# A delta-rule attention layer with a gated side branch: ScalarE's queue issues transfers that SyncE's queue issued

### Which function is being tuned?

```python
xn = layernorm(x)                                  # x: 4 x 512 x 256
q, k, v = split(silu(causal_dwconv(xn @ qkv_w.T, conv_w)))   # 16 heads of q, 4 of k and v, 128 wide
q = l2norm(q) * 128 ** -0.5;  k = l2norm(k)        # k and v serve 4 heads each
alpha = exp(log_sigmoid(xn @ gk_w.T) / 16);  beta = sigmoid(xn @ b_w.T)
def step(S, q_t, k_t, v_t, a_t, b_t):              # over 512 positions, each head
    S = S * a_t
    delta = (v_t - k_t @ S) * b_t
    S = S + outer(k_t, delta)
    return S, q_t @ S
o = rmsnorm(o) * out_norm_w * silu(xn @ g_w.T)
s = o @ o_w.T
w = lambda a: clip(round(a / (mean(abs(a)) + 1e-8)), -1, 1)
g = silu((sigmoid(xn @ w(w1).T) * (xn @ w(w2).T)) @ w(w3).T)
return x + s * g
```

### Which lines change?

ScalarE issues five kinds of transfers, each right behind one of its own stages of the task: the weights of the next task's keys and values behind P1, the gate weights behind P5, the next task's taps behind H5, the next task's query weights behind the tanh of G3, and the next task's row parts behind the exponential of QR3. The row parts become two transfers where they were six; their rows lie in another order in HX, and a constant mask follows that. SyncE keeps the first loads, the block transfers, the inverses and the output weights, which now stand ahead of the store of the inverses. The transfers for a seventeenth task, which nothing used, are gone.

```diff
@@ -370,8 +370,28 @@
             ks=3, rr=3, y=4, ye=4, o=4, oe=4, su=3, s=3, kh=3, o2=4, sr=4, fx=1, nf=1, fs=4, otp=4, ot=4,
             outp=4, acc=4).items()}
         C["outp"].start = 1
-        for name, per in dict(wkv=1, wq=1, wg=1, cl=1, wol=1, rowl=6, dgw=4, dgr=1, eye=1, tuw=1, ur=8).items():
+        for name, per in dict(wkv=1, wq=1, wg=1, cl=1, wol=1, rowl=2, dgw=4, dgr=1, eye=1, tuw=1, ur=8).items():
             C[name] = Count(sem(name + "_dma"), per, 16)
+
+        def weights(eng, n, name, lo, hi):
+            wait(eng, C["proj"], n - 1, 2 if lo == 0 else NT)
+            eng.dma_start(wt[:, lo:hi], wa[n % NG, :, lo:hi]).then_inc(C[name].sem, 16)
+
+        def gate_weights(eng, n):
+            wait(eng, C["proj"], n, 6)
+            eng.dma_start(wt[:, 2:6], wa[n % NG, :, 6:NT]).then_inc(C["wg"].sem, 16)
+
+        def taps(eng, n):
+            wait(eng, C["conv"], n - 1, 18)
+            eng.dma_start(cwt[:], cw[n % NG]).then_inc(C["cl"].sem, 16)
+
+        def row_parts(eng, n):
+            wait(eng, C["ep"], n - 1, 4)
+            wait(eng, C["qrp"], n - 1, 3)
+            eng.dma_start(GX[0:3].rearrange("p c (h t) -> p (c h) t", h=HG),
+                          rows[16 * n:16 * n + 16].rearrange("r a t -> a r t")).then_inc(C["rowl"].sem, 16)
+            eng.dma_start(HX[3:15], rows[256 + 16 * n:272 + 16 * n].rearrange("(c h) a t -> (h a) c t", h=HG)
+                          ).then_inc(C["rowl"].sem, 16)
 
         def bank(name):
             return banks[RING_AT[name] % BANKS]
@@ -467,7 +487,7 @@
                     mm.then_inc(C["sqp"].sem, 1)
 
                 def exponent(n, p, c):
-                    wait(pe, C["rowl"], n, 6)
+                    wait(pe, C["rowl"], n, 2)
                     wait_bank(pe, f"E{c}", n)
                     b = bank(f"E{c}")
                     pe.matmul(b[:, :], idb[:, :], cau[:, :].unsqueeze(1).to_broadcast([P, HG, P]), start=True, stop=False)
@@ -631,6 +651,10 @@
                     act.copy(xr[t % 2][:, :], bank(f"P{t}")[:, :])
                     act.activation(cacc[t % 2][:, :], bank(f"P{t}")[:, :], ACT.Identity,
                                    scale=cwt[:, t, 3:4]).then_inc(C["raw"].sem, 1)
+                    if t == 1 and n < NI - 1:
+                        weights(act, n + 1, "wkv", 0, 2)
+                    if t == 5:
+                        gate_weights(act, n)
 
                 def silu_tanh(n, p, t):
                     wait(act, C["conv"], n, 3 * t + 3)
@@ -638,6 +662,8 @@
                     if t < 2:
                         wait(act, C["gate"], n - 1, HG)
                     act.activation(th[t % 2][:, :], cacc[t % 2][:, :], ACT.Tanh, scale=0.5).then_inc(C["th"].sem, 1)
+                    if t == 5 and n < NI - 1:
+                        taps(act, n + 1)
 
                 def gate_tanh(n, p, h):
                     wait(act, C["proj"], n, 7 + h)
@@ -646,6 +672,8 @@
                     else:
                         wait(act, C["gate"], n, h - 1)
                     act.activation(th[h % 2][:, :], bank(f"G{h}")[:, :], ACT.Tanh, scale=0.5).then_inc(C["th"].sem, 1)
+                    if h == 3 and n < NI - 1:
+                        weights(act, n + 1, "wq", 2, 6)
 
                 def gram_scaled(n, p, _):
                     wait(act, C["kn_"], n, 1)
@@ -676,6 +704,8 @@
                     wait(act, C["bp"], n, 4)
                     wait(act, C["qt"], n, c - 1)
                     act.activation(gr[:, :], bank(f"QR{c}")[:, :], ACT.Exp).then_inc(C["eq"].sem, 1)
+                    if c == 3 and n < NI - 1:
+                        row_parts(act, n + 1)
 
                 def lc(n, p, c):
                     wait(act, C["x32"], n, c + 1)
@@ -1054,33 +1084,9 @@
 
             @block.sync
             def _(sp):
-                def weights(n, name, lo, hi):
-                    wait(sp, C["proj"], n - 1, 2 if lo == 0 else NT)
-                    sp.dma_start(wt[:, lo:hi], wa[bass.ds(n % NG, 1), :, lo:hi].rearrange("a p t k o -> (a p) t k o")
-                                 ).then_inc(C[name].sem, 16)
-
-                def gate_weights(n):
-                    wait(sp, C["proj"], n, 6)
-                    sp.dma_start(wt[:, 2:6], wa[bass.ds(n % NG, 1), :, 6:NT].rearrange("a p t k o -> (a p) t k o")
-                                 ).then_inc(C["wg"].sem, 16)
-
-                def taps(n):
-                    wait(sp, C["conv"], n - 1, 18)
-                    sp.dma_start(cwt[:], cw[bass.ds(n % NG, 1)].rearrange("a p t i -> (a p) t i")).then_inc(C["cl"].sem, 16)
-
-                def row_parts(n):
-                    wait(sp, C["ep"], n - 1, 4)
-                    wait(sp, C["qrp"], n - 1, 3)
-                    i = n % NI
-                    for a in range(3):
-                        g = rows[bass.ds(i * 16, 16), a, :].rearrange("(o r) t -> o r t", o=1)
-                        sp.dma_start(GX[a:a + 1].rearrange("p c (h t) -> p (c h) t", h=HG), g).then_inc(C["rowl"].sem, 16)
-                        h = rows[bass.ds(256 + i * 16, 16), a, :].rearrange("(c h) t -> h c t", h=HG)
-                        sp.dma_start(HX[3 + 4 * a:7 + 4 * a], h).then_inc(C["rowl"].sem, 16)
-
                 def out_weights(n):
                     wait(sp, C["outp"], n - 1, 4)
-                    sp.dma_start(wot[:], wo[bass.ds(n % NG, 1)].rearrange("a p h d -> (a p) h d")).then_inc(C["wol"].sem, 16)
+                    sp.dma_start(wot[:], wo[n % NG]).then_inc(C["wol"].sem, 16)
 
                 def blocks_out(n, p):
                     wait(sp, C["bp"], n, 4)
@@ -1109,38 +1115,21 @@
                             src = tri_d.rearrange("(b u q) r t -> b q r u t", b=4, q=2)[b, q]
                             sp.dma_start(dst, src).then_inc(C["ur"].sem, 16)
 
-                def body(k, p):
-                    n, q = k + 1, (p + 1) % 2
-                    weights(n + 1, "wkv", 0, 2)
-                    first = isinstance(k, int) and k == -1
-                    if first:
-                        gate_weights(n)
-                    blocks_out(n, q)
-                    if not first:
-                        gate_weights(n)
-                    taps(n + 1)
-                    row_parts(n + 1)
-                    weights(n + 1, "wq", 2, 6)
-                    store_inverses(n)
-                    place_inverses(n, q)
-
-                weights(0, "wkv", 0, 2)
-                taps(0)
-                weights(0, "wq", 2, 6)
+                weights(sp, 0, "wkv", 0, 2)
+                taps(sp, 0)
+                weights(sp, 0, "wq", 2, 6)
                 out_weights(0)
                 for q in range(4):
                     sp.wait_ge(s_split, 5)
                     sp.dma_start(rows[q * P:(q + 1) * P], rowp[:, q]).then_inc(s_rows, 16)
                 sp.wait_ge(s_rows, 64)
-                row_parts(0)
-                body(-1, 1)
-                body(0, 0)
-                for n in range(1, NI - 1):
-                    body(n, n % 2)
-                    out_weights(n)
-
-                for name, m in (("wkv", 1), ("wq", 1), ("cl", 1), ("rowl", 6)):
-                    wait(sp, C[name], NI, m)
+                row_parts(sp, 0)
+                for n in range(NI):
+                    blocks_out(n, n % 2)
+                    if n >= 2:
+                        out_weights(n - 1)
+                    store_inverses(n)
+                    place_inverses(n, n % 2)
 
                 wait(sp, C["o"], NI - 2, 4)
                 wait(sp, C["y"], NI - 2, 4)
@@ -1247,7 +1236,7 @@
     c[:, C_STR:C_STR + P] = p < t
     c[:, C_CAU:C_CAU + P] = np.where(p <= t, 0.0, -1e30)
     head = np.arange(HG * P)[None, :] // P
-    c[:, C_IND:C_IND + HG * P] = (p >= 3) & (p < 15) & ((p - 3) % HG == head)
+    c[:, C_IND:C_IND + HG * P] = (p >= 3) & (p < 15) & ((p - 3) // 3 == head)
     c[:, C_THREE:C_THREE + P] = p < 3
     c[:, C_ONES:C_ONES + P] = 1.0
     j = np.arange(SEQ)[None, :]
```

### What did one profiled run look like?

One profiled execution on the slowest core, in us unless ns is written; L12 is line 12 of the kernel. 1 busy time (PEld: TensorE's weight loads), 2 busy tenths in 40 slices (PEclk: granted clock), 3 DMA queues, 4 the chain that ended last, 5 costly groups with the idle time before them and its releaser, 6 DMA issues. The chain is left out here.

```text
span 1338.8 us, 21533 instructions
## 1 busy us (share of the span) xinstructions
PE 1192.9 (89%) x7202; PEld 846.8 (63%) x7202; DVE 821.2 (61%) x1622; ACT 615.9 (46%) x1269; POOL 640.6 (48%) x1233
## 2 busy tenths in 40 slices
PE   4676889998999999999999998989898999588898
PEld 3443657675767676667676666767675758375565
DVE  5444657675758575757575757576767675354433
ACT  1333455464646464646463637363636464232111
POOL 4044555555464646373728282828373746350500
PEclk9678999999999999999999999999999999798999
DMA  3011111211212120303030303030312121300111
GB/s 123 21 48 40 49 41 49 56 50 45 60 32 73 30 75 27 79 25 80 18 82 9 85 18 88 17 88 17 74 32 61 44 58 47 113 17 0 36 39 51
DMA packets 99444, 66.82 MB, mean 50 GB/s; under 512 B 76620, under 2 KB 84108, under 8 KB 99340
## 3 DMA queue, kind: packets, MB, share of 16 engines
q1 hardware_dynamic: 99340, 65.50, 18.3%
HBM read 54.60 MB, written 10.88 MB: 49 GB/s over the span
## 5 line engine op out<-in xcount | busy, mean ns | idle before, releaser
L423 PE MATMUL bank<-xnT,wt 128*128 128x512 f32 x640 | 322.2, 633 | 39.8 <-DMA wt<-in_wa 39.8
L768 DVE SCALAR_TENSOR_TENSOR taps<-taps,cwt 128x511 f32<-128x511 f32 (+2 forms) x288 | 231.7, 808 | 62.1 <-ACT taps L632 57.3
L1023 POOL TENSOR_TENSOR blkU<-blkU,blkt 128x126 f32<-128x126 f32 (+22 forms) x496 | 205.6, 415 | 38.9
L1020 POOL TENSOR_TENSOR blkt<-blkU,blkB 128x126 f32<-128x126 f32 (+22 forms) x496 | 192.8, 389 | 60.5 <-DMA blkB<-diag 22.9
L423 PEld LDWEIGHTS bank<-xnT,wt 128*128 128x128 f32 x640 | 120.5, 199 | 152.5 <-issue 102.9
L1049 POOL TENSOR_TENSOR Kh<-Kn,wk 128x512 f32<-128x512 f32 x48 | 49.7, 1050 | 223.6 <-PE bank L584 223.6
L499 PE MATMUL bank<-wot,OT 128*128 128x256 f32 x512 | 122.4, 382 | 0.0
L499 PEld LDWEIGHTS bank<-wot,OT 128*128 128x128 f32 x512 | 94.7, 190 | 25.1 <-issue 13.9
L640 ACT ACTIVATE th<-taps 128x512 f32<-128x512 f32 x96 | 60.5, 631 | 94.0 <-DVE taps L768 94.0
L1029 POOL TENSOR_TENSOR rk<-kx,nhalf 128x4 f32<-128x4 f32 x16 | 22.6, 1412 | 163.0 <-DVE kx L796 163.0
L727 ACT ACTIVATE OB<-OB,fo 128x128 f32<-128x128 f32 x256 | 81.5, 391 | 32.9 <-POOL fo L1042 32.5
(11 more groups left out here) (190 smaller groups left out, 2346.9 us busy)
## 6 DMA issues: line engine op xcount, KB each, us to landing
wt<-in_wa SPq DMA_DIRECT2D x33, 512.0 KB, 3.9
wot<-in_wo SPq DMA_DIRECT2D x16, 512.0 KB, 3.9
blkB<-diag SPq DMA_DIRECT2D x16, 512.0 KB, 3.9
wt<-in_wa SPq DMA_DIRECT2D x17, 256.0 KB, 3.8
diag<-BP SPq DMA_DIRECT2D x64, 64.0 KB, 2.1
blkU<-in_cst SPq DMA_DIRECT2D x16, 256.0 KB, 2.8
tri_d<-blkU SPq DMA_DIRECT2D x16, 256.0 KB, 4.3
U<-tri_d SPq DMA_DIRECT2D x128, 32.0 KB, 2.1
```

The source lines that it names most:

```text
L423: mm = pe.matmul(bank(name)[:, :], wt[:, t if t < 6 else t - 4, kk, :], xnT[:, kk, bass.ds((n // NG) * SEQ, SEQ)], start=(kk == 0), stop=( ...
L768: dve.scalar_tensor_tensor(a[:, d:SEQ], b[:, 0:SEQ - d], cwt[:, t, 3 - d:4 - d], a[:, d:SEQ], ALU.mult, ALU.add).then_inc(C["conv"].sem, 1)
L1020: pool.tensor_tensor(t, col, row, ALU.mult).then_inc(sub.sem, 1)
L1023: pool.tensor_tensor(u, u, t, ALU.subtract).then_inc(sub.sem, 1)
```

### How long did it take before?

| What | Value |
|---|---|
| time, median of 3 runs (lowest, highest) | 1340.64 us (1339.52, 1340.93) |
| profiled execution: time, span | 1340.57 us, 1338.8 us |
| TensorE matmul (PE) busy | 1192.9 us, 89% |
| VectorE (DVE), GpSimd (POOL), ScalarE (ACT) busy | 821.2, 640.6, 615.9 us |
| PE idle ahead of projections, ended by a transfer of wt | 39.8 us, 17 times |
| PE idle ahead of the inverses' first product (Lc), ended by DVE | 17.8 us, 8 times |
| wt transfer of 512 KB, issue to landing | 3.9 us (median) |
| mean granted clock of TensorE | 0.956 of full speed |

### Did it help?

The kernel now needs 4.3% less time.

The changed kernel takes 1282.42 us (median of 4 runs, 1279.68 to 1284.37), the kernel before 1340.43 us beside it: a ratio of 0.9567, with a 95% interval of 0.9547 to 0.9586.

The account below looks back on a forecast made before the run. The prediction took PE to set the pace, its stop at P2 for late query weights the main loss. About 25 us there, 5 from P2's matmuls and perhaps 2 from the inverses gave 1309 us, range 1294 to 1327.

Parts of the forecast that it names:

- The stop at P2 goes: PE's 2.3 us wait per task for late query weights ahead of P2 ends, gaining 1.4 to 2.0 us per task.
- the sum: Forecast total over 15 tasks: about 25 us from P2's wait, 5 us from its matmuls, perhaps 2 us from the inverses.
- The stops of 39.8 us in all: PE's waits ahead of P2 for the query weights, 2.3 us in each task, put at 39.8 us over the run.
- The inverses' earlier store: Inverses no longer stored behind row parts: VectorE waits less for them, PE less ahead of Lc, perhaps 2 us.
- The clock behind the stop: P2's four matmuls took 3.52 us in one task, 1.98 in another; part of this should go, 5 us in all.
- Issues on ScalarE push the copy of P0 by some tenths: Two row issues of about 0.5 us each behind QR3 can delay ScalarE's copy of P0 by some tenths.
- The feared slower kernel: Issues hold ScalarE 1 us or more, placing delays query weights, P0 and RY copies late: about 1350 us; slower, chance 0.05.

### Why was the prediction right in its direction and wrong in its size?

The main cause: before the change two delays, both made by the order of SyncE's queue, held each task; either of them alone keeps it within 1.4 us of its old length, and the change ends both. (A task is counted from QR3, the last of PE's three QR matmuls in it, to the next QR3.) The query weights came late, so PE stopped 2.3 us at P2, the first query projection; and the finished inverses were stored 6.2 us late, behind row transfers and weights that they have nothing to do with. A task fell from 68.84 to 65.80 us and the kernel from 1340.4 to 1282.4. With the change made but the store of the inverses held back to nearly its old place a task took 69.05 us and the kernel 1325.2 us; with the store alone brought forward and the weights left late, 67.52 us and 1313.2 us; with both in a better order on SyncE's own queue, 65.84 us and 1288.1 us.

**The stop at P2 goes, worth 1.4 to 2.0 us at the norm of the keys: right in size, wrong as a gain of the kernel by itself.** The stop was 2.34 us and is gone, and the norm of the keys (SK) begins 1.93 us earlier in a task whose clock held; the rest is lost to the squares that it reads. But the sum took this for 25 us over 15 tasks, as if nothing behind it could hold the task. With the weights early and the store of the inverses held back, PE only waited elsewhere: 1.56 us ahead of Lc, the first product with the inverses, and 0.89 us ahead of OT0, the first transposes of the task's scaled output. The stops of 39.8 us in all were not all at P2 either: those at P2 came to 33.4 us, and two more, of 3.65 and 2.69 us, stood ahead of gate tiles of the first two tasks; these were 9.49 and 3.67 us after the change.

**The inverses' earlier store is worth perhaps 2 us: this is the step that failed.** It looked only at PE's waits ahead of Lc, which were small since the stop at P2 came first and hid them. The chain of the inverses is longer: the placing, four transposes on VectorE, behind them in VectorE's order the input of the output factors, the factors on GpSimd, the scaling on ScalarE, and OT0. Before the change the transposes started 15.36 us after QR3, in a task whose clock fell at P2 as in the next one whose clock held, and both tasks took 68.9 us; after it they started 11.96 us after QR3. Brought forward alone, in the kernel before, the store was worth 26.5 us (20 to 34 by the interval of the ratio); held back in the changed kernel, it cost 42.8 us; both delays ended are worth 58, with what lies outside the tasks.

**The clock behind the stop, 5 us in all: not a term of its own.** Before, the four matmuls of P2 took 2.7 to 3.7 us in some tasks and 1.98 in others, behind stops of 2.1 to 2.5 us in both kinds, yet both were nearly equally long (68.5 to 69.4 us): what a held clock saved, PE lost again in waits for the inverses, 0.59 us ahead of Lc and 0.88 us ahead of OT0 in one such task. After the change the granted clock stays at its upper level (2.4 GHz; 1.00 of full speed) from 155 to 1095 us. The fall cost time only where the inverses were early and the stop was left: 68.6 us a task instead of 66.7.

**Issues on ScalarE push the copy of P0 by some tenths: wrong, they cost nothing.** ScalarE's copy of the first projected tile (P0) began 3.05 us after QR3 before and 3.04 after. The two row issues took 0.28 and 0.32 us, not 0.5 each, and ended before PE had P0 ready. The feared slower kernel, in which issues hold ScalarE for longer and its copies come late, was real in kind: with six row transfers on ScalarE, of 0.5 to 0.9 us each in one task, the copy came 2.5 us later and the kernel took 1308.8 us. So making them two earns 26.4 us once ScalarE issues them, and nothing in the tasks while SyncE does so in a good order.

**What was left out: 10.7 us outside the tasks.** Ahead of them 4.1 us, and here GpSimd sets the pace: the first QR3 stands behind its first inversion, which began at 77.57 us instead of 82.81 and ended at 106.6 instead of 110.7. The blocks that it inverts came earlier for two reasons. PE's first wait for the row parts, which SyncE loads in two transfers instead of six, fell from 3.73 to 1.31 us (with six again, and the rest of the change, the first QR3 came 2.5 us later). And SyncE no longer issues the gate weights ahead of the blocks; the other 1.6 us are put down to that from the traces, not from a run. The gate weights themselves went out later, at 77.10 behind ScalarE's copy instead of 73.55, and PE waited 9.49 us for them instead of 3.65; the first QR3 came earlier even so, as PE waits for the inversion behind them (8.32 us ahead of QR3, 7.01 before). Behind the tasks 6.6 us: in the last task PE had waited 9.9 us ahead of Lc for inverses that stood behind transfers for a task that doesn't exist; that wait is gone, and some of it is lost again behind it. Leaving out these transfers was not run alone, so their share stays open.

The better order on SyncE came within 5.6 us of the change, and what it lacked lies outside the tasks: in its profiled run the first QR3, at 112.73 us, was 4.1 us later than with the change (its first inversion began at 82.86), and the stretch behind the last was 4.5 us longer, with a wait of 4.29 us left ahead of Lc. The Trainium skill, page "DMA: Bandwidth & Descriptors", section "Issuing engines are not separate DMA queues", says that transfers run on the same 16 engines whichever engine issues them, and that issuing from several saves only the time to issue. In the tasks the trace agrees: there the two kernels differ by 0.04 us.

### What carries over to other kernels?

A queue that issues transfers in a fixed order makes each of them wait for the events of all ahead of it: compare, for each issue, when its own data were ready with when it went out, and count the gap even where the engine that sets the pace hardly waits for it. A small wait behind a larger one is no measure of what it is worth; follow the late data through every engine to the next place where the pace setter reads them, and hold back one delay at a time. When issues move to a computing engine, make them few, because there they hold up the work behind them.

### What did the runs show of the hardware that was not expected?

- ScalarE's queue issued the query weights at 765.88, while the tanh of G3 that stands ahead of them in the program began at 766.69: here an issue whose own wait was met did not wait until the activation ahead of it had run. The weights so went out 0.45 us before QR3, not 0.95 after it as forecast.
- One of the two new row transfers, over 3 or 12 partitions, took 0.27 to 0.51 us to issue on ScalarE (medians 0.27 and 0.32), one of the old six 0.48 to 0.58 on SyncE and 0.50 to 1.29 on ScalarE.
- The 256 KB store of the inverses took 4.3 us to land when it was issued 0.46 us behind the 512 KB of query weights in one queue, and 2.1 us when issued 0.37 us ahead of them in the same queue (2.0 with the change). The order made the difference here, not how close they were.
